# Maximum blocks of at most 512 keys in four single PSUM banks

**Profiler page.** How to read it: one execution, slowest core, us unless ns; L and a number is a source line. 1 busy time by engine, 2 the same in 40 slices (tenths; PEclk the granted TensorE clock), 3 DMA queues, 4 the chain that set the end, 5 groups by cost and what they waited for, 6 DMA issues and landing times.

```text
span 963.3 us, 19167 instructions
## 1 busy us (share of the span) xinstructions
PE 849.1 (88%) x6346; PEld 495.6 (51%) x6346; DVE 628.5 (65%) x1473; ACT 498.8 (52%) x990; POOL 222.3 (23%) x243
## 2 busy tenths in 40 slices
PE   4989898888899998878699999999987788999995
PEld 2665665655577755444333333333343455677653
DVE  6688788777344447748577777767746766344466
ACT  4645454643355534453466666666656652555421
POOL 1201111355000047200231221121111363000173
PEclk9999999999999999789799999999999989999998
DMA  9399200022133323262310010011000022343244
GB/s 346 109 405 378 81 12 1 29 72 75 48 121 124 114 88 99 82 163 95 73 37 20 19 37 18 19 35 36 0 2 1 29 91 80 96 125 124 82 120 126
DMA packets 56301, 86.95 MB, mean 90 GB/s; under 512 B 7908, under 2 KB 44900, under 8 KB 56036
## 3 DMA queue, kind: packets, MB, share of 16 engines
q1 hardware_dynamic: 49648, 68.96, 21.7%
q0 software_dynamic: 6144, 16.79, 5.5%
q10 hardware_dynamic: 432, 0.17, 0.1%
HBM read 41.00 MB, written 45.35 MB: 90 GB/s over the span
## 4 chain that ended last, share of the span: by engine, by line
PE 60%; DVE 26%; ACT 6%; issue 5%; DMA 1%; POOL 1%; SPq 0%; DVEq 0%; ACTq 0%
PE mid L680 8%; PE ybank L1580 7%; PE mid L624 7%; DVE mxs L1507 6%; PE ybank L702 5%; PE ybank L641 5%; PE mid L1498 5%; PE low L1545 3%; PE low L670 3%; PE ybank L583 2%; DVE x L1212 2%; PE mid L567 2%; PE mid L691 2%; PE ybank L1545 1%; PE ybank L1402 1%
## 5 line engine op out<-in xcount | busy, mean ns | idle before, releaser
L1507 DVE TENSOR_REDUCE mxs<-mid 128x1 f32<-128x256 f32 (+7 forms) x256 | 182.3, 752 | 67.0 <-PE mid L1500 66.5
L1558 ACT ACTIVATE shared<-low 128x512 f32<-128x512 f32 (+2 forms) x192 | 91.4, 505 | 63.1 <-PE low L1545 62.8
L641 PE MATMUL ybank<-wh,shared 128*128 128x256 f16 (+1 forms) x384 | 77.1, 288 | 14.4 <-DVE shared L1177 12.1
L1223 DVE SCALAR_TENSOR_TENSOR shared<-mid,shared 128x176 f32<-128x176 f32 x78 | 26.7, 342 | 93.7 <-ACT shared L885 93.7
L680 PE MATMUL mid<-wh,shared 128*128 x312 | 85.6, 322 | 0.0
L1256 POOL DMA_INDIRECT shared<-scratch_outputs,shared x32 | 32.0, 1001 | 217.0 <-DMA scratch_outputs<-hT 208.0
L868 ACT ACTIVATE shared<-mid 128x512 f32<-128x512 f32 (+1 forms) x48 | 28.6, 596 | 99.1 <-PE mid L624 99.0
L881 ACT COPY shared<-low 128x512 f16<-128x512 f16 x78 | 45.7, 586 | 57.7 <-PE low L670 57.5
L1186 DVE SCALAR_TENSOR_TENSOR shared<-mid,shared 128x512 f32<-128x512 f32 (+1 forms) x48 | 33.2, 691 | 65.0 <-PE mid L624 44.3
L853 ACT ACTIVATE hT<-mid,small 128x512 f16<-128x512 f32 x64 | 43.2, 687 | 50.0 <-PE mid L567 49.9
L583 PE MATMUL ybank<-wh,hT 128*128 128x256 f16 x256 | 59.6, 275 | 6.7 <-DVE x L1166 6.6
(11 more groups left out here) (321 smaller groups left out, 2055.2 us busy)
## 6 DMA issues: line engine op xcount, KB each, us to landing
scratch_tokens<-shared SPq DMA_DIRECT2D x34, 512.0 KB, 7.4
stage<-in_w SPq DMA_DIRECT2D x20, 535.5 KB, 6.6
hT<-scratch_tokens SPq DMA_DIRECT2D x78, 128.0 KB, 2.0
scratch_outputs<-hT SPq DMA_DIRECT2D x78, 128.0 KB, 2.0
scratch_operands<-hT SPq DMA_DIRECT2D x48, 128.0 KB, 1.8
shared<-scratch_operands SPq DMA_DIRECT2D x16, 208.0 KB
x<-in_x SPq DMA_DIRECT2D x4, 512.0 KB, 9.4
out_x<-x SPq DMA_DIRECT2D x4, 512.0 KB, 3.0
```

What stands on the lines that cost most here:

```text
L641: last = nc.tensor.matmul(ybank[:, t // 2, (t % 2) * D:(t % 2 + 1) * D], us[r_, q % 3, t * P:(t + 1) * P], ws[r_, O_SP + c * D:O_SP + (c + ...
L1507: nc.vector.tensor_reduce(mxs[:, v:v + 1], flat[:, 0:(qt + 1) * P], AX.X, ALU.max).then_inc(mx_done, 1)
L1558: nc.scalar.activation(prob_t[s % 3][:, j, c0:512], s_bank[e % 3][:, c0:512], ACT.Exp, scale=1 / SS).then_inc(exp_done, 1)
```

**Old kernel.**

| Quantity | Value |
|---|---|
| time, median of 3 runs | 965.7 us (965.13 to 966.31) |
| the profiled execution: its own time / the span of its records | 965.07 us / 963.3 us |
| TensorE (PE) busy | 849.1 us, 88% |
| VectorE (DVE) busy | 628.5 us, 65% |
| ScalarE (ACT) busy | 498.8 us, 52% |
| GpSimd (POOL) busy | 222.3 us, 23% |
| chain that ended last, by engine | PE 60%, DVE 26%, ACT 6%, issue 5% |
| the reductions of line 1507 | 256 of them, 182.3 us busy, idle 67.0 us before them |

**Reference program.**

```python
def _L1_attn_ref(x, Wq, bq, Wk, bk, Wv, bv, Wo, bo):      # B=2, S=1024, E=256, H=16, D=16
    q, k, v = proj(Wq, bq), proj(Wk, bk), proj(Wv, bv)    # [B, H, S, D]
    scores = einsum('bhqd,bhkd->bhqk', q, k) / sqrt(D)
    scores = where(causal, -inf, scores) + alibi_bias     # -slope[h] * |k - q|
    probs = softmax(scores, axis=-1)
    return einsum('bhqk,bhkd->bhqd', probs, v).transpose(0, 2, 1, 3).reshape(B, S, E) @ Wo.T + bo

x = x + 0.5 * ffn(layernorm(x));  x = x + wkv(layernorm(x));  x = x + 0.5 * ffn(layernorm(x))
x = x + 0.5 * moe(layernorm(x))
x = x + _L1_attn_ref(layernorm(x), ...)
x = x + 0.5 * moe(layernorm(x))
```

**Change tried.** The first pass's blocks are cut at 512 keys, so that a block takes one bank. The 16 blocks a unit whose queries lie in the second half of the sequence become two each, 48 blocks a unit in all. The tiles are the four single banks of `mid` in rotation, and a block waits for the one four places earlier. The two maxima of such a row are joined by `ALU.max` in the instruction that negated them; the sign is taken by ScalarE in its copy. The weights by which the blocks are spread over the slots change with them. A unit's turn count is rounded up to a multiple of four (52), and VectorE counts the missing ones at the end of a unit.

```diff
@@ -60,6 +60,7 @@
 assert KR + NBAND <= KM
 QC = T // 512
 MU = QH * TT
+MI = MU + MU // 2
 MROW = T * 2
 SS = 16.0
 MASK = -60000.0
@@ -1292,13 +1293,21 @@
 
         def block_of(v):
 
-            return v % LIGHT // GT, GT * (v // LIGHT) + v % GT
+            if v < LIGHT:
+                return v // GT, v % GT, 0
+            w = (v - LIGHT) // 2
+            return w // GT, GT + w % GT, (v - LIGHT) % 2
+
+        def keys_of(v):
+
+            _, qt, part = block_of(v)
+            return min(512, (qt + 1) * P - 512 * part)
 
 
         SLOT_COLS = [512 - span(t // QH) for t in range(QH * NS)]
-        BLOCK_COLS = [192 + P * (block_of(v)[1] + 1) for v in range(MU)]
+        BLOCK_COLS = [160 + keys_of(v) for v in range(MI)]
         M_SLOTS = {}
-        for v in range(MU):
+        for v in range(MI):
             share = sum(BLOCK_COLS[:v]) / sum(BLOCK_COLS)
             at = next(t for t in range(QH * NS) if sum(SLOT_COLS[:t + 1]) >= share * sum(SLOT_COLS))
             M_SLOTS.setdefault(at, []).append(v)
@@ -1312,19 +1321,19 @@
                 M_ORDER += M_SLOTS.get(QH * s_ + j_, [])
             M_ORDER += [OUT_AT[s_]] if s_ in OUT_AT else []
         M_PLACE = {what: at for at, what in enumerate(M_ORDER)}
-        MR = len(M_ORDER)
-        assert MR % 2 == 0 and MU % 2 == 0
+        MR = -(-len(M_ORDER) // 4) * 4
+        assert MI % 4 == 0
         MT_STEP = (9, 2)
 
         def m_count(u, place):
 
-            return MR * u + MU + 2 + place + 1
+            return MR * u + MI + 4 + place + 1
 
         def m_bank(place):
-            return mid[:, 2 * (place % 2):2 * (place % 2) + 2, :]
+            return mid[:, place % 4, :]
         QKV_M = {}
-        for v in range(MU):
-            QKV_M.setdefault(1 + 9 * v // MU, []).append(v)
+        for v in range(MI):
+            QKV_M.setdefault(1 + 9 * v // MI, []).append(v)
 
         def blocks_after(a, o):
             return QKV_M.get(5 * (a - NG // B) + o, ())
@@ -1485,35 +1494,40 @@
 
         def pe_max_block(pe, u, par, v):
 
-            j, qt = block_of(v)
+            j, qt, part = block_of(v)
             if isinstance(u, int) and u == 0:
                 pe.wait_ge(mx_done, v + 1)
                 dst = m_bank(v)
             else:
-                pe.wait_ge(mx_done, m_count(u - 1, M_PLACE[v] - 2))
+                pe.wait_ge(mx_done, m_count(u - 1, M_PLACE[v] - 4))
                 dst = m_bank(M_PLACE[v])
-            n = (qt + 1) * P
-            for q in range(-(-n // 512)):
-                w = min(512, n - q * 512)
-                nc.tensor.matmul(dst[:, q, 0:w], qop[par][0:KM, qt // GT, j, (qt % GT) * P:(qt % GT + 1) * P],
-                                 kop[par][0:KM, q, j, 0:w], start=True, stop=False, skip_group_check=True)
-            nc.tensor.matmul(dst[:, qt // 4, (qt % 4) * P:(qt % 4 + 1) * P], ident[:], masks[:],
-                             start=False, stop=True, skip_group_check=True).then_inc(s_ready, 1)
+            n = keys_of(v)
+            diagonal = part == qt // GT
+            last = nc.tensor.matmul(dst[:, 0:n], qop[par][0:KM, qt // GT, j, (qt % GT) * P:(qt % GT + 1) * P],
+                                    kop[par][0:KM, part, j, 0:n], start=True, stop=not diagonal, skip_group_check=True)
+            if diagonal:
+                last = nc.tensor.matmul(dst[:, n - P:n], ident[:], masks[:], start=False, stop=True,
+                                        skip_group_check=True)
+            last.then_inc(s_ready, 1)
 
         def dve_max_block(dve, u, v):
-            qt = block_of(v)[1]
-            dve.wait_ge(s_ready, MU * u + v + 1)
-            flat = m_bank(v if isinstance(u, int) and u == 0 else M_PLACE[v]).rearrange("p a b -> p (a b)")
-            nc.vector.tensor_reduce(mxs[:, v:v + 1], flat[:, 0:(qt + 1) * P], AX.X, ALU.max).then_inc(mx_done, 1)
+            _, qt, part = block_of(v)
+            at = v if v < LIGHT else LIGHT * (1 + part) + (v - LIGHT) // 2
+            dve.wait_ge(s_ready, MI * u + v + 1)
+            src = m_bank(v if isinstance(u, int) and u == 0 else M_PLACE[v])
+            nc.vector.tensor_reduce(mxs[:, at:at + 1], src[:, 0:keys_of(v)], AX.X, ALU.max).then_inc(mx_done, 1)
 
 
         def dve_max_end(dve, u, h):
-            v = (h + 1) * LIGHT - 1
-            dve.wait_ge(mx_done, v + 3 if isinstance(u, int) and u == 0 else m_count(u - 1, M_PLACE[v]))
+            v = (LIGHT, MI)[h] - 1
+            dve.wait_ge(mx_done, v + 5 if isinstance(u, int) and u == 0 else m_count(u - 1, M_PLACE[v]))
             if not isinstance(u, int) or u:
                 dve.wait_ge(mt_ready, 2 * u - 1 + h)
-            nc.vector.tensor_scalar(mneg[:, h, :], mxs[:, h * LIGHT:(h + 1) * LIGHT], -1.0, None,
-                                    ALU.mult).then_inc(mneg_done, 1)
+            if h == 0:
+                nc.vector.tensor_copy(mneg[:, 0, :], mxs[:, 0:LIGHT]).then_inc(mneg_done, 1)
+            else:
+                nc.vector.tensor_tensor(mneg[:, 1, :], mxs[:, LIGHT:2 * LIGHT], mxs[:, 2 * LIGHT:MI],
+                                        ALU.max).then_inc(mneg_done, 1)
 
         def mt_bank(h):
 
@@ -1525,7 +1539,7 @@
 
         def act_max_end(act, u, par, h):
             act.wait_ge(mt_ready, 2 * u + h + 1)
-            nc.scalar.copy(mT[:, par, h, :], mt_bank(h).bitcast(F16)).then_inc(mT_done, 1)
+            nc.scalar.activation(mT[:, par, h, :], mt_bank(h).bitcast(F16), ACT.Copy, scale=-1.0).then_inc(mT_done, 1)
 
         def sp_max_row(sp, u, par, h):
             sp.wait_ge(mT_done, 2 * u + h + 1)
@@ -1592,11 +1606,11 @@
 
             if last:
                 return mid[:, 1 + 2 * i, :]
-            return m_bank(M_PLACE[(OUT_FIRST, OUT_LAST)[i]])[:, 0, :]
+            return m_bank(M_PLACE[(OUT_FIRST, OUT_LAST)[i]])
 
         def pe_out(pe, u, i, last=False):
             if not last:
-                pe.wait_ge(mx_done, m_count(u + i, M_PLACE[(OUT_FIRST, OUT_LAST)[i]] - 2))
+                pe.wait_ge(mx_done, m_count(u + i, M_PLACE[(OUT_FIRST, OUT_LAST)[i]] - 4))
             pe.wait_ge(o32_done, 2 * u + i + 1)
             for t in range(GT):
                 last_ = nc.tensor.transpose(out_bank(i, last)[:, t * P:(t + 1) * P], o32[:, t * P:(t + 1) * P],
@@ -1631,7 +1645,7 @@
                     for v in M_SLOTS.get(QH * s + j, ()) if nxt else ():
                         if v == 0 and not prev:
                             pe.wait_ge(const_in[1], 32)
-                        if v % LIGHT == 0:
+                        if v in (0, LIGHT):
                             pe.wait_ge(half_in[1 - par][v // LIGHT], 32 * (i + par + 1))
                         pe_max_block(pe, u + 1, 1 - par, v)
                 if s == 1 and not nxt:
@@ -1683,8 +1697,11 @@
                     dve_out(dve, u, 0)
                 else:
                     dve_max_block(dve, u + 1, what)
-                    if (what + 1) % LIGHT == 0:
-                        dve_max_end(dve, u + 1, what // LIGHT)
+                    if what in (LIGHT - 1, MI - 1):
+                        dve_max_end(dve, u + 1, int(what >= LIGHT))
+            for at in range(len(M_ORDER), MR):
+                dve.wait_ge(mx_done, m_count(u, at - 1))
+                dve.sem_inc(mx_done, 1)
 
 
         def pe_att_turn(pe, a):
@@ -2108,7 +2125,7 @@
         @block.vector
         def _(dve):
             nc.vector.memset(decayw[:], 1.0).then_inc(decay_done, 1)
-            dve.sem_inc(mx_done, 2)
+            dve.sem_inc(mx_done, 4)
             dve.sem_inc(pl_done, 2)
             dve.sem_inc(v_done, 1)
             dve.wait_ge(x0_in_done, 16)
```

More of the change, by code:

```diff
@@ L270, in block_kernel @@
         o32 = t16[:].rearrange("p a b -> p (a b)").bitcast(F32)
-        mxs = sb("mxs", [P, MU], F32)
+        mxs = sb("mxs", [P, MI], F32)
         mneg = sb("mneg", [P, QC, MU // QC], F16)
```

**Outcome.** Faster: a run takes 3.1% less time than it did.

The kernel with the change takes 935.3 us (median of 4 runs, 932.9 to 940.4) against 965.7 us before. The ratio is 0.9692, with a 95% interval of 0.9651 to 0.9733: 30.4 us faster. Its profiled execution has a span of 932.7 us, against 963.3 us.

A forecast was written before the change was run, and what follows sets the result against it. The prediction took TensorE to set the attention loop's pace, stalled by a rotation of two with VectorE: 965.7 us, minus 15 over seven units, plus 1 for unit 0's blocks, gives about 952 us, between 941 and 964.

The forecast's parts named there:

- The stall on TensorE: In the attention loop, TensorE's weight loads and matmuls wait 5.1 us a unit for VectorE; some 3.5 us is real stall.
- How much of it comes back: Over the seven units holding blocks of the next one, 2.1 us a unit of the 3.5 returns, 15 us in all.
- The price of the 16 added reductions a unit: On VectorE in the attention loop, 139 ns each adds 2.2 us a unit, which still fits beside TensorE.
- Unit 0's blocks: In their stretch VectorE is already busy 25.2 of 30 us; its 2.2 us more take about 1 us back.
- The way to the other side: VectorE itself limits the stalled stretches; its added 2.2 us show in all eight units, 983 us at worst; slower: chance 0.10.

**Why the prediction missed the size.**

The forecast was 952 us, with a range of 941 to 964 us. The kernel takes 935.3 us. The direction held, and so did the mechanism (TensorE stalled on banks that VectorE hadn't reduced yet); the gain is 30.4 us in place of 13.7, 2.2 times what was expected, because the heavy half and the spread over the slots were priced too low or not at all. The main cause of the measured outcome is the depth of the rotation of PSUM banks between TensorE and VectorE: with the whole change but two banks in place of four, the kernel took 989.3 us, and TensorE waited 52.6 us of 160 us of the loop for the reductions, against 1.5 us with four and 25.2 us in the kernel before, with its two pairs of banks. By the medians the gain came in three steps of like size: four banks for the light half (11 us), the cut of the heavy half, by which its blocks also get four (9 us), and the spread of the blocks over the slots (10 us).

- **The stall on TensorE.** The forecast took 3.5 us a unit of the 5.1 us of waits as real, by judgment and not by a working. The size held, in part by luck: from the transposes of the light half's maxima, at 462.6 and 697.3 us before and 459.1 and 668.7 us after, seven units apart, a unit took 33.5 us and takes 29.9 us, 3.6 less. TensorE's waits for the reductions fell from 25.2 to 1.5 us in 160 us, while its waits for the exponentials before scores into `low` rose from 15.9 to 22.9.
- **How much of it comes back.** This is the step that failed: 2.1 us a unit were expected, since the light half would give nearly all of its stalls and the heavy half would keep much of its own. 3.6 us came. With four banks for the light half alone the kernel took 953.4 us (11.1 us faster than the 964.5 us beside it); with the heavy half alone cut and in four banks, and the new spread over the slots, it took 955.4 us (9.2 faster); and cutting the heavy half on top of the light half's four banks, in the slots of before, took the 953.4 us to 945.6. So the light half alone gave less than the 15 us in which the forecast had it nearly whole, and the heavy half, which was to give little, gave nearly as much as the light one. That the heavy half has the same PSUM in finer pieces was read as the same slack. It isn't: with pairs of banks TensorE must find both free, and VectorE gets nothing until both are written; with single banks a block is handed over and a bank given back at every 512 keys. The earlier hand-over alone is a small part: taking it away again, with the blocks in their old slots, lengthened the loop by 1.9 us. That the banks given back one by one make the rest is what remains by exclusion; it wasn't undone by itself.
- **The spread over the slots.** This is the second step that failed: it wasn't in the sum at all. With all of the change but its blocks in the slots of before, the kernel took 945.6 us: 10.3 us of the gain come from where the blocks stand, and in the slots of before TensorE's weight loads wait 10.5 us in 160 us for the reductions, against 1.5. The kernel's own formula shows what changed: 32 blocks stood in 29 of a unit's 48 slots, 48 stand in 40; the light half's share of the unit fell from 8192 / 24576 = 33% of the weights to 7680 / 26112 = 29%, which gives the heavy rows more of the loop. Which of the two, the finer pieces or the shares, pays was not tried.
- **The price of the 16 added reductions a unit.** Taken as 139 ns each, 2.2 us a unit. That is the fixed part of one reduction's recorded duration, but back to back the next one starts before it ends: with only the reductions cut, VectorE's busy time rose by 57 ns for each added one, and the time by 1.9 us in all, not by up to 18. The Trainium skill's page "Perfetto Trace Analysis", section "Optimizing Scalar/DVE Operations", says that a profiled latency holds a write-acknowledgement part that overlaps the next instruction; the trace agrees that they overlap (512 keys 0.68 us long, 0.60 us apart). The page's sizes don't fit: it gives an engine-busy overhead of about 125 ns for VectorE on PSUM and about twice that in the profiled latency, and here the added time was 57 ns and the fixed part of the duration 139 ns. The measurement decides.
- **Unit 0's blocks.** Expected to take about 1 us back, since VectorE was busy 25.2 of 30 us there. With only the reductions cut, from the first reduction to the first exponential it took 40.8 us against 40.0, so the price was about right; what was left out is that the deeper rotation pays here too. With the whole change it became 1.9 us shorter, with VectorE busy 27.5 of 30 us, and with four banks for the light half alone 1.7 us shorter. With the heavy half alone in four banks it became 2.3 us longer, but there TensorE's granted clock was 0.50 from 433 to 436 us, where it was 1.00 before, so how much of that is the edit's is open.
- **The way to the other side** (VectorE itself is the limit in the stalled stretches, no rotation shortens them and its added time shows, 972 to 983 us) fails on both counts. With only the reductions cut the time was 966.4 us, 1.9 above the kernel before, and with four banks TensorE's waits for the reductions all but vanished.

By the length of the loop, each in one execution, the steps are 266.0 us before; 255.8 with the light half in four banks; 249.9 with the heavy half cut as well, in the old slots; 239.7 with the new spread. That is 10.2, 5.9 and 10.2 us, 26.3 in all. The medians of the whole kernel give about 11, 9 and 10 us; the profiled execution of the light half's kernel took 3.9 us less than its median, so the border between the first two steps is uncertain by some us. The heavy half and the new spread without the light half's banks gave 12.3 us, not the 16.1 us that they gave on top of them. Two causes would do this, and neither was tried: a lag left by one half that is carried into the other, and the light half's blocks standing closer together in the new spread while they still have pairs.

**What to carry to other kernels.**

Where a producer and a consumer both wait for each other, look at the rotation's depth, not at either one's busy time: VectorE was 72% busy and TensorE stalled all the same. TensorE's idle time by the records was less than half of what came back here (11.4 of 26.3 us), so read its waits, not its idle time. A tile that takes two banks only because a row is long can be cut at the bank, if its partial results are joined in an instruction that is there anyway; and once it is cut, try a new spread of the pieces, which was a third of the gain here. Price an added instruction in a busy stretch by the distance of starts, not by the recorded duration.

**What the runs showed of the hardware.**

VectorE's reductions from PSUM overlap in the records: 512 keys last 0.68 us and follow each other after 0.60 us, 128 keys last 0.28 us and are followed after 0.19 us. From the two distances the slope is (0.60 - 0.19) / 384 = 1.07 ns a column, and 0.60 - 512 x 1.07 / 1000 leaves about 0.05 us a reduction, beside the 139 ns that the durations alone give (1219 ns for 1024 keys, 679 for 512).

The stretch behind attention, with the same instructions everywhere, took 225.0 to 228.6 us in the eight traces, and it goes by TensorE's mean granted clock over it: 0.97 of full speed where it took 225.0 us, 0.96 in the four traces with 225.6 to 225.8, and 0.95 in the three with 227.5 to 228.6. (Full speed is 2.4 GHz, the lower level 1.2.) In steps of 15 us it was 0.89 in four on end in the kernel before, from 765.8 to 825.8 us, with TensorE busy 10.5, 10.8, 15.0 and 11.2 us in them and 13.5 in the step ahead of them; in the kernel with only the light half in four banks it was 0.89 in only two such steps. What makes that clock differ between executions of the same instructions wasn't found.
